# One decoder layer: output projection, its layer norm, routing and shared expert as one stage

## The diff under test

`project_attention` and `route_and_share` become one function, `finish_attention`, with one order of work on each engine. The output projection's weights and the shared expert's are loaded during the softmax stage, into the places of keys that it has already read (the keys of batches 3 to 7 now lie in `K_late`, which stays allocated). In the tile loop the sum and the norm are made in place in X, the transpose of a normalised tile follows two tiles later, a block's logits are made as soon as its tiles are there, and the choice of experts is made for the first 12 tiles and then for the last four. Shared hidden parts, down products and tables are interleaved; GpSimd makes the low part of the hidden rows; small tiles lie in the place of the attention's output. In the softmax stage the transposes of queries and keys go by whole groups of eight heads instead of halves, the maxima have a transpose bank of their own, the queries four buffers instead of three, AHEAD is 4 instead of 5, and the value products of four heads are issued together. The other functions keep their work. The core of the diff, without most of what it removes:

```diff
+def prefetched(spare):
+    return Prefetched(wo=spare[:, 0:HK], gu=spare[:, HK:2 * HK], dn=spare[:, 2 * HK:2 * HK + FF // P])
...
+            at = prefetched(K[1])
+            sp.wait_ge(k_padded, (EARLY_B + 2) * NG)
+            sp.dma_start(at.wo, w_out).then_inc(landed.wo, 16)
+            sp.wait_ge(k_padded, (EARLY_B + 4) * NG)
+            sp.dma_start(at.gu, w_gu[E]).then_inc(landed.gu, 16)
+            sp.wait_ge(k_padded, B * NG)
+            sp.dma_start(at.dn, w_down[E]).then_inc(landed.dn, 16)
...
             for n in range(N):
                 for h in range(G):
                     exps(n, h)
-                    if h < 4 and n + 2 < N:
-                        keep_k(n + 2, h // 2, h % 2)
+                    if h == 0 and n:
+                        keep_pv(n - 1, 0)
+                    if h in (1, 2) and n + 2 < N:
+                        keep_k(n + 2, h - 1)
                     if h == 4 and n:
                         keep_pv(n - 1, 1)
-                    if h == 4 and n + 1 < N:
+                    if h == 6 and n + 1 < N:
                         keep_m(n + 1)
-                    if h == 7:
-                        keep_pv(n, 0)
...
             def turn_m(n):
                 pe.wait_ge(shift_lo, n + 1)
-                pe.wait_ge(kT_ready, 2 * min(n + 1, N - 1) + 1)
-                if n == N - 1:
-                    pe.wait_ge(qm_ready, n)
...
             for n in range(N):
                 for h in range(G):
                     shifted_scores(n, h)
                     ahead(raw_scores, n, h)
-                    if h < 2 and n + 2 < N:
-                        turn_k(n + 2, h)
-                    if h == 1 and n:
+                    if h == 1 and n + 2 < N:
+                        turn_k(n + 2)
+                    if h == 3 and n:
+                        values(n - 1, 1)
                         turn_back(n - 1, 0)
-                    if h in (2, 3) and n:
-                        values(n - 1, 1, h - 2)
-                    if h == 4 and n + 1 < N:
+                    if h == 5 and n + 3 < N:
+                        turn_q(n + 3)
+                    if h == 5 and n + 1 < N:
                         turn_m(n + 1)
-                    if h in (5, 6):
-                        values(n, 0, h - 5)
-                    if h == 7 and n:
-                        turn_back(n - 1, 1)
-                    if h in (6, 7) and n + 3 < N:
-                        turn_q(n + 3, h - 6)
-            turn_back(N - 1, 0)
-            for kt in range(TB):
-                values(N - 1, 1, kt)
...
+def finish_attention(nc, X, A, spare, xh, xl, landed, gate_cols, expert_bias, shape_consts, x_rows, sums, tables):
...
-            sp.wait_ge(consts, 4)
-            sp.dma_start(sums[0][T:T + P], zeros[:, :]).then_inc(spare_stored, 16)
-            sp.dma_start(by_tile(sums[1]), zeros[:, :].unsqueeze(1).to_broadcast([P, NT + 1, HID])).then_inc(zeros_stored, 16)
+            sp.wait_ge(zeroed, 1)
+            sp.dma_start(sums[0][T:T + P], zeros).then_inc(zeros_stored, 16)
+            sp.dma_start(by_tile(sums[1]), zeros.unsqueeze(1).to_broadcast([P, NT + 1, HID])).then_inc(zeros_stored, 16)
...
+            def hid_split(c):
+                for m in range(MK):
+                    pool.wait_ge(h_hi, MK * c + m + 1)
+                    pool.tensor_tensor(hid_l[c][:, m], hid[:, m], hid_h[c][:, m].bitcast(F32), ALU.subtract).then_inc(h_lo, 1)
+            hid_split(0)
+            hid_split(1)
             for t in range(NT):
+                if t in (4, 8):
+                    hid_split(t // TPB + 1)
                 i = t % 2
                 pool.wait_ge(onehot, t + 1)
                 wait(pool, tabled, t - 1)
...
+            def x_split(t):
+                act.wait_ge(x_turned, t + 1)
+                if t == 3 * TPB:
+                    act.wait_ge(zeros_stored, 32)
+                act.copy(xh[:, :, columns(t)], turned(4 + t % 2)).then_inc(x_hi, 1)
...
             act.copy(gw_h[:, :, :], gw_raw[:, :, :]).then_inc(gw_hi, 1)
-            act.wait_ge(gu_landed, 16)
-            act.copy(gu_h[:, :, :], gu_raw).then_inc(gu_hi, 1)
-            for c in range(NBLK):
-                act.wait_ge(routed, c + 1)
-                act.copy(lcols[:, c * W:(c + 1) * W], banks[0:E, c]).then_inc(lcopied, 1)
-            act.wait_ge(lturned, 1)
-            act.activation(score[:, :, :].rearrange("p t e -> p (t e)"), banks[:, 4, 0:NT * E], ACT.Sigmoid).then_inc(sigmoided, 1)
-            act.wait_ge(dn_landed, 16)
-            act.copy(dn_h[:, :, :], dn_raw).then_inc(dn_hi, 1)
+            for t in range(NT):
+                if t + 1 < NT:
+                    a_split(t + 1)
+                root(t)
+                if t >= 2:
+                    x_split(t - 2)
+                if t == 2:
+                    act.wait_ge(landed.gu, 16)
+                    act.copy(gu_h[:, :, :], gu_raw).then_inc(gu_hi, 1)
+                if t >= 6 and t % TPB == 2:
+                    logits(t // TPB - 1)
+            sigmoid(EARLY, 3)
+            x_split(NT - 2)
+            x_split(NT - 1)
+            act.wait_ge(landed.dn, 16)
+            act.wait_ge(out_done, NT)
+            act.copy(dn_h, dn_raw).then_inc(dn_hi, 1)
+            logits(3)
+            sigmoid(LATE, 4)
             for c in range(NBLK):
                 for m in range(MK):
...
+            def statistics(t):
+                dve.wait_ge(out_done, t + 1)
+                dve.tensor_tensor(X[:, t], banks[:, 2 + t % 2], X[:, t], ALU.add).then_inc(added, 1)
+                dve.wait_ge(added, t + 1)
+                dve.bn_stats(stats[:, t], X[:, t]).then_inc(stat, 1)
+                dve.wait_ge(stat, 2 * t + 1)
+                dve.bn_aggr(mv[:, t], stats[:, t]).then_inc(stat, 1)
+            def normalise(t):
+                dve.wait_ge(rooted, t + 1)
+                dve.reciprocal(std[:, t:t + 1], std[:, t:t + 1]).then_inc(inverted, 1)
+                dve.wait_ge(inverted, t + 1)
+                dve.tensor_scalar(X[:, t], X[:, t], mv[:, t, 0:1], std[:, t:t + 1], ALU.subtract, ALU.mult).then_inc(normal, 1)
+            def choose(part, number):
+                tiles = range(part.start, part.stop)
+                shape = [P, len(tiles), E]
+                dve.wait_ge(sigmoided, number)
...
+            def number(part, count):
+                dve.tensor_copy(total[:, part], chosen[:, part]).then_inc(chosen_ready, 1)
+                dve.wait_ge(chosen_ready, count)
+                order = prefix_sums(step, dve, total[:, part], psum_a[:, part], E)
...
+            def add_down(d):
+                dve.wait_ge(down, d + 1)
+                dve.tensor_tensor(X[:, d], X[:, d], banks[:, 4 + d % DOWN_BANKS], ALU.add).then_inc(summed, 1)
+            a_split(0)
+            for k in range(HK):
+                dve.wait_ge(wo_hi, k + 1)
+                dve.tensor_tensor(wo_l[:, k], wo_raw[:, k], wo_h[:, k].bitcast(F32), ALU.subtract).then_inc(wo_lo, 1)
+            for t in range(NT):
+                statistics(t)
+                if t + 1 < NT:
+                    a_split(t + 1)
+                if t >= 2:
+                    x_split(t - 2)
+                normalise(t)
+            x_split(NT - 2)
+            x_split(NT - 1)
+            dve.wait_ge(eb_landed, 16)
+            choose(EARLY, 1)
+            number(EARLY, 1)
+            choose(LATE, 2)
             gate(0)
-            place()
-            dve.wait_ge(rows_stored, 16)
-            for c in range(NBLK):
-                for t in range(c * NT // NBLK, (c + 1) * NT // NBLK):
-                    one_hots(t)
-                if c + 1 < NBLK:
-                    gate(c + 1)
-                add_down(c)
+            number(LATE, 2)
+            dve.wait_ge(shapes_landed, 16)
+            upto = counts()
+            gate(1)
+            end = place(upto)
+            pick(weight, weight_k)
+            enter()
+            one_hots(0)
+            one_hots(1)
+            dve.wait_ge(rows_stored, 16 * NBLK)
+            for d in range(TPB):
+                add_down(d)
+            gate(2)
+            one_hots(2)
+            add_down(4)
+            one_hots(3)
+            for d in range(5, 8):
+                add_down(d)
+            one_hots(4)
+            one_hots(5)
+            gate(3)
+            one_hots(6)
+            one_hots(7)
+            for t in range(8, NT):
+                add_down(t)
+                one_hots(t)
+            own(end)
             read_tables()
...
+            def project(t):
+                pe.wait_ge(a_hi, t + 1)
+                pe.wait_ge(a_lo, t + 1)
+                wait(pe, added, t - 1)
+                i = t % 2
+                product(banks[:, 2 + i], [(a_h[i][:, k], a_l[i][:, k], wo_h[:, k], wo_l[:, k]) for k in range(HK)],
+                        wo_lo if t == 0 else None).then_inc(out_done, 1)
+            def turn_x(t):
+                pe.wait_ge(normal, t + 1)
...
+            def hidden_part(c, m, j):
```

(172 more changed lines are left out.)

457 lines of the change are left out of this document (168 added, 289 removed).

## The program it belongs to

```python
logits = jnp.einsum('bqhd,bkhd->bhqk', q, k) * scale      # 32 heads of 16, 256 keys per batch
w = jax.nn.softmax(logits, axis=-1)
attn = jnp.einsum('bhqk,bkhd->bqhd', w, v)
x = _layernorm(x + attn.reshape(b, n, 512) @ Wout + bout)
...
scores = jax.nn.sigmoid(x @ gate_w.T)                      # 16 experts
_, topk_idx = lax.top_k(scores + expert_bias[None, :], 4)
topk_w = jnp.take_along_axis(scores, topk_idx, axis=-1)
topk_w = topk_w / jnp.sum(topk_w, axis=-1, keepdims=True)
...
routed, _ = lax.scan(step, jnp.zeros_like(x), (w_gate, w_up, w_down, combine.T))
shared = jax.nn.silu(x @ sw_gate.T) * (x @ sw_up.T) @ sw_down.T
x = _layernorm(x + routed + shared)
```

## Baseline

| | us |
|---|---|
| median of 3 runs (1903.72 to 1906.49) | 1906.16 |
| the profiled execution | 1907.83 |
| its span | 1905.7 |
| TensorE matmul busy | 1661.6 (87%) |
| VectorE busy | 1319.4 (69%) |
| ScalarE busy | 816.1 (43%) |
| GpSimd busy | 745.6 (39%) |

### Profiler output for the unedited kernel

The page is one execution under the profiler, slowest core; times in us unless marked ns, Lnnn a source line. Parts: engine busy times, 40 slices in busy tenths (PEclk is TensorE's granted clock), DMA queues, the critical chain, the costliest instruction groups (busy, mean ns, idle before and its releaser), DMA issues. The chain is left out here.

```text
span 1905.7 us, 30487 instructions
## 1 busy us (share of the span) xinstructions
PE 1661.6 (87%) x11042; PEld 1417.1 (74%) x11042; DVE 1319.4 (69%) x2342; ACT 816.1 (43%) x1246; POOL 745.6 (39%) x630
## 2 busy tenths in 40 slices
PE   7999999999999599799999967785759999999980
PEld 6988898898889477566666645554559999999970
DVE  6777767777777577577777745546647777777766
ACT  4333323333323233478788752220025555555540
POOL 5233213222222255423223330013327777777750
PEclk9999999999999799799999988887779999999995
DMA  6201001000000100000000000060159999999977
GB/s 221 78 1 49 8 1 34 23 1 1 1 1 1 56 20 14 6 2 1 2 1 2 1 23 0 0 225 22 45 201 270 284 277 283 284 280 281 282 167 273
DMA packets 63541, 177.40 MB, mean 93 GB/s; under 512 B 6192, under 2 KB 20656, under 8 KB 55856
## 3 DMA queue, kind: packets, MB, share of 16 engines
q1 hardware_dynamic: 42352, 126.31, 18.4%
q0 software_dynamic: 21056, 49.30, 12.2%
HBM read 133.64 MB, written 41.94 MB: 92 GB/s over the span
## 5 line engine op out<-in xcount | busy, mean ns | idle before, releaser
L1019 DVE TENSOR_REDUCE top<-banks 128x2 f32<-128x512 f32 x256 | 175.8, 689 | 78.2 <-PE banks L1109 75.4
L224 POOL TENSOR_TENSOR ql<-feat,qh 128x512 fp32r<-128x512 f32 x64 | 92.8, 1449 | 215.7 <-ACT qh L291 215.7
L974 ACT ACTIVATE probs<-banks 128x512 f32<-128x512 f32 x256 | 149.2, 596 | 47.5 <-PE banks L1117 44.0
L439 PE MATMUL banks<-xl,wh 128*128 128x256 f32 x512 | 150.6, 294 | 0.0
L1818 POOL DMA_INDIRECT sums_first<-result,target x47 | 109.6, 2331 | 99.5 <-DVE result L1895 78.9
L439 PE MATMUL banks<-xh,wl 128*128 128x256 f32 x512 | 147.3, 288 | 0.0
L439 PE MATMUL banks<-xh,wh 128*128 128x256 f32 x512 | 146.8, 287 | 0.0
L1878 DVE TENSOR_TENSOR gu_l<-Q,gu_h 128x2048 fp32r<-128x2048 f32 x47 | 107.6, 2289 | 42.7 <-ACT gu_h L1837 42.6
L1837 ACT CAST gu_h<-Q 128x2048 fp32r<-128x2048 f32 x47 | 89.5, 1903 | 88.3 <-DMA Q<-in_w_gu 88.2
L1117 PE MATMUL banks<-qT,kT 128*128 128x256 f32 x512 | 125.4, 326 | 0.5 <-ACT probs L974 0.3
L1809 POOL DMA_INDIRECT rows<-x_rows,source x94 | 107.1, 1139 | 28.8 <-issue 28.8
(11 more groups left out here) (352 smaller groups left out, 5322.5 us busy)
## 6 DMA issues: line engine op xcount, KB each, us to landing
Q<-in_w_gu SPq DMA_DIRECT2D x48, 1024.0 KB, 8.4
Q<-in_w_down SPq DMA_DIRECT2D x48, 512.0 KB, 6.4
w_raw<-in_w_qkv SPq DMA_DIRECT2D x12, 512.0 KB, 5.5
sums_second<-zeros SPq DMA_DIRECT2D x1, 4352.0 KB, 20.2
x_raw<-in_x_cols SPq DMA_DIRECT2D x8, 512.0 KB, 4.5
wo_raw<-in_w_attn_out SPq DMA_DIRECT2D x4, 1024.0 KB, 7.3
X<-in_x_tok SPq DMA_DIRECT2D x1, 4096.0 KB, 14.5
x_rows<-X SPq DMA_DIRECT2D x1, 4096.0 KB, 18.1
```

The source lines that it names most:

```text
L224: pool.tensor_tensor(ql[:, 2 * i:2 * i + 2], feat[:, 2 * i:2 * i + 2], qh[:, 2 * i:2 * i + 2].bitcast(F32), ALU.subtract).then_inc(q_lo, 1)
L439: mm = pe.matmul(out, a, c, start=(i == 0), stop=(i == len(terms) - 1))
L974: act.activation(probs[h][:, :, :], p_shift[h % 2], ACT.Exp).then_inc(exped, 1)
L1019: dve.tensor_reduce(top[n % 2][:, :, h], p_raw[h % 2], AX.X, ALU.max).then_inc(maxed, 1)
```

## Measured

Faster: a run takes 4.3% less time than it did.

The kernel after takes 1822.26 us (1820.72 to 1827.42) against 1904.94 us before (the median of four runs, three of which are those above): a ratio of 0.957, 95% interval 0.955 to 0.959, or about 82 us less. The forecast was 1826 us, range 1799 to 1860 us.

What follows compares the result with a forecast made beforehand. No engine was taken as full in the 273 us between softmax stage and gathers, while TensorE bounds the softmax stage. Savings of 28 + 49 + 3 = 80 us take 1906 to 1826 us, range 1799 to 1860 us.

Steps and rivals of the forecast that it cites:

- About 80 us less, 1826 us: Whole kernel: 28 us in the first part, 49 us in the second and 3 us in the softmax stage are saved.
- 16 tables of 3.2 us: Second part: 16 table steps, each 2.1 us of GpSimd and 1.1 us of waiting, summed to 50 us.
- The softmax stage is TensorE's at 46.8 of 50 us, so little is to be had: Softmax stage: TensorE nearly full; fewer, larger copies and early weight loads save only 3 us.
- Each tile of the output projection ends in a chain up to the turn, and two tiles of slack free it: Tile loop: chain of output, sum, statistics, root, normalise, turn; slack cuts a tile from 6.7 to 5.3 us.
- period of 5.3 us: Tile loop: TensorE's own 4.9 us per tile plus a quarter of a routing block; 85 us for 16 tiles.
- The first part takes 93 us: Last softmax write to last split: 85 us of tiles plus 8 us of entry, against 121 us before; 28 us saved.
- The entry: From the last softmax write to the first sum: 8 us with weights already loaded, against 14.3 us before.
- Numbering 38 us, tables and tail 65 us: Second part, up to the gathers: 38 us of numbering, 50 us of tables, 15 us of interruptions and tail; 49 us saved.
- The reordered softmax loop exposes a wait of 2.7 us in each step: Softmax loop, rival: shared transpose banks cause this wait in 32 steps, 86 us, giving 1913 us; chance of slower 0.03.

## Review

### Why the total was right and its parts were not

**The cause of the outcome.** Two gains of different kinds make the 82 us. The joined stage shortens the stretch from the last softmax write to the first gather from 273.0 to 220.6 us, 52.5 us. The largest pieces of it are VectorE's waits, 19.0 us for the logits and 17.3 us for TensorE's products beside the tables, and the tile loop's clock, which no longer falls to the lower level: 14.5 us. The new order of the softmax loop gives the rest: with it alone put into the kernel before, the kernel took 1878.3 us against 1908.1 us on the same chip, 30 us less.

**"About 80 us less, 1826 us": right, and by cancellation.** Forecast were 3 us in the softmax stage and 77 us behind it; 29.6 and 52.5 us came. That 27 us too few on one side met 24.5 us too many on the other is luck. (Two slips in the sums are small: 16 tables of 3.2 us are 51 us and not 50, and 1826 and 86 us are 1912 us and not 1913.)

**"The softmax stage is TensorE's at 46.8 of 50 us, so little is to be had": this step failed.** A TensorE that is busy 94% of the time was read as one that can't do its work faster. After the change it is busy for the same 46.8 us in 50 and issues 465 matmuls instead of 419. What it lost before lay inside the busy time: each change from the fp32r score products to a cluster of fp32 work (values, transposes) and back. With the value products of four heads issued together and nothing else changed, the kernel took 1887.4 us against 1908.1 us on the same chip; busy time per step fell 0.62 us for two clusters fewer, and a 0.28 us wait for the maxima went as well (the last steps of the stage gave 8 us back, in a wait for the maxima). With the whole new order, four clusters fewer in a step (counted in the two timelines, eight before), it fell from 9.73 us to (220 - 14.2)/23.5 = 8.76 us, 0.97 us, 0.24 us per cluster. By the Trainium skill (TensorEngine Tiling (Array Packing), Key Properties) a change of the tiling mode drains the engine. The value products, 17 columns wide and placed four to a bank, look like such a mode, and the trace agrees in that a change to them and back costs time, 0.31 us with what a cluster costs in itself. But the transposes, which use the whole array, show a late start too: a pair of score products behind them spans 0.48 us, behind its like 0.40 us. Whether the mode or the number format is what costs was not tried; nor were the other parts of the new order (buffers, banks, AHEAD) one by one.

**"Each tile of the output projection ends in a chain up to the turn, and two tiles of slack free it": wrong mechanism.** With the turn put back to one tile of slack the kernel took 1822.9 us, the same. What holds a tile is the next tile's low part, which VectorE makes behind the sum and the statistics of this one: 5.79 us per tile at the full clock before, 5.34 us after. Of this difference 0.27 us lie between the start of the sum and that of the low part (1.83 and 1.56 us), where the step that added epsilon is gone. The larger part of the loop's gain is the clock: granted 0.83 of the full 2.4 GHz on average in the window before, so part of the tiles ran at 1.2 GHz, and 1.00 in the same place after. Of the 15 periods from sum to sum, nine took 7.2 to 7.5 us and six 5.7 to 5.9 us before; after, one took 6.8 us and none was longer. From the first sum to the last the loop took 101.4 us and takes 84.5 us. Of these 16.9 us, 15 tiles at 0.45 us make 6.8 us; the old loop at its full-clock pace would have taken 86.9 us, so 14.5 us are the clock. Back come 2.8 us for the logits inside (6.4, 6.4 and 6.0 us in three periods instead of 5.34 us) and 1.5 us for the one period at the lower clock. With the logits taken out of the loop the clock stayed at 1.00, so they are not what holds it up, and the old loop dropped to 0.83 behind the new softmax stage too. TensorE's gap in front of a tile was 1.9 to 2.2 us in the old loop and is 1.0 to 1.5 us in the new one behind its second tile; whether that is what keeps the level was not tried, and the cause stays open. The prediction priced the loop at TensorE's own work and had no term for the clock. Its period of 5.3 us was meant to hold the logits; measured are 5.34 us without them and 5.63 us on average.

**"The first part takes 93 us": it took 102.4 us.** The loop came to 84.5 us for 15 periods instead of 80. From the last sum to the end of the last split, with shared hidden products between the last turns, it took 8.7 us, where the sum had one more period of 5.3 us. The entry was sized well: 9.2 us against 8, and 14.3 us before. The early load is about 3 us of the 5 us gained; with the loads put back to the start of the stage the kernel took 1828.8 us, which is not clear of noise against 1822.3 us.

**"Numbering 38 us, tables and tail 65 us": the first held, the second did not.** From the choice to the first one-hots VectorE took 40.2 us, and the wait of 19 us for the logits that stood in front of it is gone. With the first three blocks' logits made behind the tile loop and not inside it, the kernel took 1833.7 us, 9 us more than the change by the ratios. Tables and tail took 78.1 us, 23.3 us less than the 101.4 us before. The mechanism was as forecast: VectorE's waits for TensorE in that stretch fell from 40.5 to 23.2 us, and 6.1 us of splits of the hidden rows went to GpSimd, 23.4 us together (no run changed either alone). VectorE's waits there, the kernel before and then the kernel after:

```profile
DVE X L1634 <- PE banks L1654: 24.2, 16, 6.1
DVE at_place L1602 <- PE banks L1699: 16.3, 6, 6.7
```
```profile
DVE Q L1559 <- PE banks L1620: 14.4, 3, 5.3
DVE x2h L1535 <- PE banks L1700: 4.9, 3, 2.5
DVE X L1563 <- PE banks L1620: 2.5, 3, 1.9
DVE Q L1542 <- PE banks L1700: 1.4, 1, 1.4
```

(The columns are us in total, times, the longest us.) But 78.1 us are 13 us more than forecast, since TensorE was counted as fed throughout: its fourth down product needs a bank that VectorE frees by a sum, and the sums stood behind the places, the picked weights and two pairs of one-hots. TensorE waited 13.9 us for them and started again at the lower clock, 0.43 us from one product to the next instead of 0.23 us. With the first of these sums put ahead of the places and the next three right behind them, the kernel took 1813.4 us, a ratio of 0.951 against 0.957, about 10 us less than the change, and the first gather came 210.5 us after the last softmax write instead of 220.6 us. Of the 24.5 us by which the gain behind the softmax stage was forecast too high (77 against 52.5 us), this wait is the largest single piece that a run showed.

**"The reordered softmax loop exposes a wait of 2.7 us in each step": it did not.** A new wait came, for the exponentials, 0.5 us per step, and older ones of 0.7 us went.

### What to carry to other kernels

Before calling a stage full because an engine is busy, compare how many instructions it issues per microsecond with what the same instructions take in an undisturbed row: in the trace of the kernel before, a pair of score products took 0.32 us from start to start behind a change of kind and 0.24 us behind its like. Group small products of one kind, and in a loop of several engines look for the operation that the next round's first product waits for, not for the end of this round's chain. When work is interleaved by hand, follow each bank to the instruction that frees it: a sum of 0.7 us placed 14 us too late in VectorE's order cost the whole kernel about 10 us.

### What the runs showed of the hardware

A change between the kinds of product on TensorE cost 0.24 to 0.31 us per cluster of fp32 work among fp32r products, all of it inside busy time: 9.73 us of it per softmax step with eight clusters, 9.11 us with six, 8.76 us with four. Part of this can be the other edits of the kernel with four.

A VectorE operation of 0.69 us took 2.18 us beside a GpSimd product of 2.08 us. VectorE's rows and then GpSimd's, kernel after:

```profile
1288.04 2.18 DVE L1535 TENSOR_TENSOR x2h<-shapes,Q 128x512 fp32r<-128x512 f32 x1
```
```profile
1287.60 2.08 POOL L1353 TENSOR_TENSOR wo_l<-Q 128x1128 fp32r<-128x1128 f32 x1 [1.09 <-DVE Q L1537]
1290.76 2.07 POOL L1353 TENSOR_TENSOR a_parts<-Q 128x1128 fp32r<-128x1128 f32 x1 [1.09 <-DVE Q L1537]
```

The one-hots end at 1290.22 us, 0.54 us behind the end of GpSimd's product at 1289.68 us, so all but about 0.15 us of their 0.69 us falls behind it: the two follow one another. And a pair of one-hots with its table product takes 3.16 us. By the Trainium skill (SBUF — State Buffer, SBUF: two separate sides) the pair of ports that VectorE and GpSimd share is an exclusive lock that the first to start holds for its whole instruction, when VectorE reads two SBUF inputs and GpSimd reads SBUF too. The trace agrees: GpSimd's product started first, at 1287.60 us, and VectorE's operation, which reads `shapes` and `Q`, ended only behind it.
